# Graph attention on one core: the third score unit in a bank of the row maxima, a fourth mask written by VectorE, and the projection emptied first

### Which function is being tuned?

```python
h = jnp.maximum(_layernorm(x, axis=-1), 0.0)          # x: (16, 512, 256)
q = (h @ Wq + bq).reshape(b, n, H, HD)                # H = 8 heads, HD = 32
k = (h @ Wk + bk).reshape(b, n, H, HD)
v = (h @ Wv + bv).reshape(b, n, H, HD)
scores = jnp.einsum('bqhd,bkhd->bhqk', q, k) / jnp.sqrt(jnp.float32(HD))
scores = scores + (1.0 - adj)[None, None, :, :] * -1000000000.0   # adj: 512 x 512
attn = jax.nn.softmax(scores, axis=-1)
out = jnp.einsum('bhqk,bkhd->bqhd', attn, v).reshape(b, n, d)
return x + (out @ Wo + bo)
```

### What does the change do?

Three of a slot's four score units now alternate between the two banks `ps_prob`, and the third uses `ps_max[0]` once VectorE has taken the first row maximum there. The mask comes from ScalarE for the first and third unit, from a product for the second, and from VectorE for the fourth (a product before). VectorE empties the projection ahead of the slot's first maximum, and writes its mask after the second. ScalarE takes the fourth exponential in the next slot, after it has emptied the projection. In slots with group sums, the mask stands ahead of the transposed sums on VectorE. The transposes of the activations come one slot later, their normalisation is spread over three slots, and the first slot is -12.

```diff
--- before.py
+++ after.py
@@ -35,12 +35,13 @@
     SLOTS = 2 * TT
     MAX_AHEAD = 6
     PV_BEHIND = 2
-    FIRST_SLOT = -13
+    FIRST_SLOT = -12
     LAST_SLOT = SLOTS * (B + 1)
     JOBS = ("v0", "q1", "k1", "o0", "v1", "o1", "q0", "k0")
     JOB_OF = (1, 1, 1, -1, 1, -1, 2, 2)
-    H_AT = 3
+    H_AT = 4
     SUMS_BEHIND = 5
+    MATRIX_MASKS = (1,)
     WARM_UP = 40
     STEPS = 8
 
@@ -155,6 +156,7 @@
         max_rows_ready = sem("max_rows_ready")
         max_stacked = [sem(f"max_stacked{g}") for g in range(DT)]
         seeded = sem("seeded")
+        vector_seeded = sem("vector_seeded")
         scores_done = sem("scores_done")
         probs_ready = sem("probs_ready")
         added = sem("added")
@@ -193,13 +195,33 @@
                     return j, b
             return None, 0
 
+        def bank_of(q):
+
+            s, j = divmod(q, G)
+            return ps_max[0] if j == 2 else ps_prob[(3 * s + min(j, 2)) % 2]
+
+        def bank_user(q):
+
+            s, j = divmod(q, G)
+            if j == 2:
+                return q - G
+            s, i = divmod(3 * s + min(j, 2) - 2, 3)
+            return s * G + (0, 1, 3)[i]
+
         def by_matrix(q):
 
-            return q % 2 == 1 or q == 0
+            return q % G in MATRIX_MASKS or q < 2
+
+        def by_vector(q):
+
+            return q % G == G - 1
 
         def seeds(q):
 
-            return sum(not by_matrix(i) for i in range(q + 1))
+            return sum(not by_matrix(i) and not by_vector(i) for i in range(q + 1))
+
+        def vector_seeds(q):
+            return sum(by_vector(i) for i in range(q + 1))
 
         def group_summed(s):
 
@@ -391,6 +413,8 @@
                     wait(pe, job_hi[f"k{g}"], b + 1)
                 wait(pe, max_taken, (n * TT + t) * G)
 
+                if has_group((s - 1) // TT):
+                    wait(pe, probs_ready, (s - 1) * G + 3)
                 if group_summed(s - 1) is not None:
                     pe.wait_ge(sums_turned, group_summed(s - 1) + 1)
                 if half_h(s - 1):
@@ -444,17 +470,19 @@
                     return
                 b, g = divmod(n, DT)
                 q = s * G + j
-                dst = ps_prob[q % 2]
+                dst = bank_of(q)
                 if k == 0:
                     wait(pe, stacked[g][j], (b + 1) * 48)
                     if j == 0:
                         wait(pe, max_stacked[g], (b + 1) * 128)
                 if by_matrix(q):
-                    wait(pe, probs_ready, q - 1)
+                    wait(pe, probs_ready, bank_user(q) + 1)
                     if q == 0:
                         pe.wait_ge(maskT_ready, TT)
                         pe.wait_ge(pick_stacked, 16 * DT * TT)
                     pe.matmul(dst[:, :], mask_diag[:, :], maskT[:, k, :], start=True, stop=False)
+                elif by_vector(q):
+                    wait(pe, vector_seeded, vector_seeds(q))
                 else:
                     wait(pe, seeded, seeds(q))
 
@@ -587,6 +615,17 @@
                 dve.tensor_tensor_reduce(masked_out[j % 2][:, :], ps_max[j][:, :], mask[:, t, :], 1.0, -3e38, ALU.add, ALU.max,
                                          row_max[n % DT][:, t, j:j + 1]).then_inc(max_taken, 1)
 
+            def seed(s, j):
+
+                q = s * G + j
+                if not 0 <= q < GROUPS * TT * G:
+                    return
+                if q < G:
+                    dve.wait_ge(maskT_ready, TT)
+                wait(dve, probs_ready, bank_user(q) + 1)
+                dve.tensor_scalar(bank_of(q)[:, :], maskT[:, q // G % TT, :].bitcast(fp32), MASK_SCALE, None,
+                                  ALU.mult).then_inc(vector_seeded, 1)
+
             def low_maxima(s):
                 n = group_maxima(s)
                 if n is None:
@@ -698,17 +737,22 @@
 
             for s in range(FIRST_SLOT, LAST_SLOT):
                 take_out(s)
-                maximum(s, 0)
                 if s == -9:
                     dve.wait_ge(bias_ready, 1)
                 low_part(s)
+                maximum(s, 0)
                 maximum(s, 1)
-                invert(s)
-                maximum(s, 2)
-                low_maxima(s)
+                seed(s, 3)
+                if group_summed(s) is None:
+                    maximum(s, 2)
+                    low_maxima(s)
+                    maximum(s, 3)
+                else:
+                    invert(s)
+                    maximum(s, 2)
+                    maximum(s, 3)
+                    normalize(s)
                 low_h(s)
-                maximum(s, 3)
-                normalize(s)
                 layer_norm(s)
                 if s == -9:
                     weight_low("v", 3)
@@ -739,7 +783,7 @@
                     wait(act, attn_done, (n - 1) * TT + k + 1)
                 if j == 0 and n > 0:
                     wait(act, added, adds(n - 1, max(k, 1), G - 1))
-                act.activation(probsT[k][:, j, :], ps_prob[q % 2][:, :], ACT.Exp).then_inc(probs_ready, 1)
+                act.activation(probsT[k][:, j, :], bank_of(q)[:, :], ACT.Exp).then_inc(probs_ready, 1)
 
             def seed(s, j):
 
@@ -749,8 +793,12 @@
                 k = q // G % TT
                 if q < 4:
                     act.wait_ge(maskT_ready, TT)
-                wait(act, probs_ready, q - 1)
-                act.activation(ps_prob[q % 2][:, :], maskT[:, k, :].bitcast(fp32), ACT.Copy,
+                wait(act, probs_ready, bank_user(q) + 1)
+                if j == 2 and has_group((s + MAX_AHEAD) // TT):
+                    act.wait_ge(max_taken, (s + MAX_AHEAD) * G + 1)
+                if j == 2 and group_summed(s) is not None:
+                    act.wait_ge(sums_turned, group_summed(s) + 1)
+                act.activation(bank_of(q)[:, :], maskT[:, k, :].bitcast(fp32), ACT.Copy,
                                scale=MASK_SCALE).then_inc(seeded, 1)
 
             def high_part(s):
@@ -805,8 +853,8 @@
 
             def layer_norm(s):
                 b, f = s // SLOTS + 2, s % SLOTS
-                if has(b) and b > 0 and f in (1, 2):
-                    norm(b, (2 * f - 2, 2 * f - 1))
+                if has(b) and b > 0 and f in (1, 2, 3):
+                    norm(b, ((0,), (1,), (2, 3))[f - 1])
 
             weight_high("k")
             norm(0, range(TT))
@@ -819,15 +867,15 @@
             for s in range(FIRST_SLOT, LAST_SLOT):
                 high_part(s)
                 take_v(s)
+                seed(s, 0)
+                exponential(s - 1, 3)
                 exponential(s, 0)
                 seed(s, 2)
                 exponential(s, 1)
                 take_maxima(s)
                 high_h(s)
                 exponential(s, 2)
-                seed(s + 1, 0)
                 layer_norm(s)
-                exponential(s, 3)
                 if s in (-8, -7):
                     for k in ((0, 1) if s == -8 else (2, 3)):
                         act.wait_ge(adj_turned, k + 1)
```

### Where does the old version spend its time?

How to read it: one execution, slowest core, us unless ns; L and a number is a source line. 1 busy time by engine, 2 the same in 40 slices (tenths; PEclk the granted TensorE clock), 3 DMA queues, 4 the chain that set the end, 5 groups by cost and what they waited for, 6 DMA issues and landing times.

```text
span 797.0 us, 13174 instructions
## 1 busy us (share of the span) xinstructions
PE 694.3 (87%) x3805; PEld 382.1 (48%) x3805; DVE 525.2 (66%) x1447; ACT 551.2 (69%) x1000; POOL 561.1 (70%) x540
## 2 busy tenths in 40 slices
PE   5568898989899898989899898989899898998885
PEld 4434445545454544544455554545454555454332
DVE  2576676767677776766777676776777676776311
ACT  3317777787767687777777777777868778777660
POOL 3106686877868686897868687796868688778683
PEclk8979999999999999999999999999999999999996
DMA  5213444433244544333444443324454442333410
GB/s 171 68 41 83 109 109 123 123 89 106 76 113 108 135 110 112 107 83 88 106 134 109 123 123 93 107 80 105 107 136 109 123 118 54 105 84 98 107 54 26
DMA packets 64454, 80.83 MB, mean 101 GB/s; under 512 B 9216, under 2 KB 39296, under 8 KB 64384
## 3 DMA queue, kind: packets, MB, share of 16 engines
q1 hardware_dynamic: 64384, 79.99, 38.1%
HBM read 19.01 MB, written 8.39 MB: 34 GB/s over the span
## 4 chain that ended last, share of the span: by engine, by line
PE 40%; ACT 23%; issue 15%; DVE 10%; POOL 9%; ACTq 1%; SPq 1%; DMA 1%; POOLq 0%; DVEq 0%
ACT probsT L742 11%; PE ps_prob L461 9%; POOL sums L357 7%; PE ps_attn L425 7%; PE ps_job L509 6%; DVE parts L606 5%; PE ps_job L528 5%; ACT parts L766 4%; ACT normed L803 4%; PE ps_max L403 3%; DVE masked_out L587 3%; PE ps_max L437 3%; PE ps_prob L457 3%; PE ps_job L521 3%; ACT hT_hi L787 2%
## 5 line engine op out<-in xcount | busy, mean ns | idle before, releaser
L742 ACT ACTIVATE probsT<-ps_prob 128x512 f32<-128x512 f32 x512 | 303.2, 592 | 164.4 <-PE ps_prob L461 156.2
L587 DVE CUSTOM_DVE_ANT_0 masked_out<-ps_max,mask 128x512 f32<-128x512 f32 x512 | 332.6, 683 | 74.2 <-PE ps_max L403 74.2
L357 POOL TENSOR_TENSOR sums<-sums,probsT 128x512 f32<-128x512 f32 x256 | 319.4, 1288 | 2.3 <-ACT probsT L742 2.2
L357 POOL TENSOR_TENSOR sums<-probsT 128x512 f32<-128x512 f32 x128 | 160.9, 1284 | 119.2 <-ACT probsT L742 118.0
L461 PE MATMUL ps_prob<-stacks 104*128 104x512 f32 x512 | 225.1, 440 | 9.4 <-ACT ps_prob L753 7.7
L461 PEld LDWEIGHTS ps_prob<-stacks 104*128 104x128 f32 x512 | 96.9, 189 | 141.3 <-issue 109.4
L753 ACT ACTIVATE ps_prob<-maskT 128x512 f32<-128x512 f32 x255 | 153.9, 604 | 8.2
L425 PE MATMUL ps_attn<-probsT,v_sb 128*32 128x512 f32 x1024 | 137.9, 611 | 0.7 <-issue 0.7
L457 PE MATMUL ps_prob<-maskT,mask_diag 128*128 128x512 f32 x257 | 117.3, 457 | 2.1 <-DMA stacks<-max_rows 1.9
L528 PE MATMUL ps_job<-wo_raw,attnT 128*128 128x256 f32 x256 | 81.4, 405 | 20.8 <-DVE parts L606 17.3
L403 PE MATMUL ps_max<-parts 32*128 32x512 f32 x512 | 65.8, 501 | 17.9 <-DVE row_max L587 14.8
(11 more groups left out here) (74 smaller groups left out, 806.9 us busy)
## 6 DMA issues: line engine op xcount, KB each, us to landing
stacks<-parts SPq DMA_DIRECT2D x384, 128.0 KB, 2.6
y<-in_x_dram SPq DMA_DIRECT2D x16, 512.0 KB, 4.1
out_dram<-y SPq DMA_DIRECT2D x32, 256.0 KB, 2.2
x_in<-in_x_dram SPq DMA_DIRECT2D x15, 512.0 KB, 3.8
stacks<-max_rows SPq DMA_DIRECT2D x256, 8.0 KB
adj_raw<-in_adj_dram SPq DMA_DIRECT2D x1, 1024.0 KB, 7.6
x_in<-in_x_dram SPq DMA_DIRECT2D x4, 128.0 KB, 2.2
wq_raw<-in_L_gnn_Wq_dram SPq DMA_DIRECT2D x1, 256.0 KB, 3.6
```

Of the source, the lines that this page charges most:

```text
L357: pool.tensor_tensor(sums[g][:, j, :], first, probsT[k][:, j, :], ALU.add).then_inc(added, 1)
L587: dve.tensor_tensor_reduce(masked_out[j % 2][:, :], ps_max[j][:, :], mask[:, t, :], 1.0, -3e38, ALU.add, ALU.max, row_max[n % DT][:, t, j: ...
L742: act.activation(probsT[k][:, j, :], ps_prob[q % 2][:, :], ACT.Exp).then_inc(probs_ready, 1)
```

### How fast was the old version?

| | |
|---|---|
| Time, median of 3 runs | 796.02 us (793.48 to 802.11) |
| Profiled execution: its time, its span | 798.91 us, 797.0 us |
| TensorE matmul busy | 694.3 us, 87% of the span, 3805 instructions |
| VectorE busy | 525.2 us, 66% |
| ScalarE busy | 551.2 us, 69% |
| GpSimd busy | 561.1 us, 70% |
| Mean granted TensorE clock | 0.969 |
| Chain that ended last, by engine | PE 40%, ACT 23%, issue 15%, DVE 10%, POOL 9% |
| The chain's share in L457 (mask by product) | 3% |
| The chain's share in L766 and L606 (emptying q and k) | 4% and 5% |

### What was predicted before the run?

The prediction took a slot to be bounded by TensorE together with its waits. Saved products -12, earlier emptying of the projection's bank -28 and added VectorE masks +10 gave -30 us, or 766 us, range 744 to 790.

### What happened to the run time?

Slower: a run takes 4.1% more time than it did.

The changed kernel takes 830.61 us (829.63 to 831.42) against 797.97 us before: slower, ratio 1.041, 95% interval [1.0346, 1.0473]. Its profiled execution took 831.36 us, its span is 829.3 us.

What follows compares the result with a forecast made beforehand.

Steps and rivals of the forecast that it cites:

- fits in idle time: 128 masks added on VectorE, estimated 77 us at 66% load, mostly absorbed; 0.3 us allowed per slot with sums, 10 us.
- The saved products: On TensorE, 128 of 257 mask products go; half of their roughly 24 us in the chain, about 12 us, gained.
- The forecast's 604 ns for the mask: ScalarE's time for the same copy, used to estimate VectorE's 128 added masks at 77 us.
- The early emptying of the projection: TensorE waits less for the projection's bank, the fourth exponential's 0.58 us leaving; two thirds of 43 us, 28 us, gained.
- The way named for a slower result: VectorE's mask waits for the first exponential every slot, delaying two maxima and the next quad: about 833 us; slower chance 0.11.

### Why was the prediction wrong?

The forecast was 766 us, 30 us faster; measured were 830.61 us, 32.6 us slower. The main cause is VectorE's mask of the fourth unit: with that mask made by a product of TensorE again and all the rest of the change kept, the kernel takes 742.79 us, 87.8 us less. And most of this is the mask's place in the slots with group sums: with the sums transposed ahead of the mask, and nothing else moved, it takes 776.10 us, 54.5 us less. With the product, and a third maximum taken ahead of the sums, it takes 736.20 us, 0.921 of before; the kernel of 736.20 us below is this one. A batch has eight slots, of which the second and the sixth have group sums.

- **The step that failed: the added VectorE work "fits in idle time", at 0.3 us in each of the 32 slots with sums, 10 us in all.** In those slots the mask waits for the first exponential, which comes late because TensorE makes the sums ahead of the first unit. VectorE stood 1.70 us there in one such slot of the trace, and what others wait for was queued behind. First the transposed sums, and with them ScalarE's mask of the third unit, which shares their bank: TensorE waited 42.9 us for it, and 5.9 us with the sums ahead of the mask. Then the last two maxima and the activations' low part, which free the banks for the next slot's products: TensorE waited 50.6 us there, still 49.7 with the sums ahead of the mask, and 14.4 with the product. The slots grew from 5.74 and 5.98 us to 8.32 and 8.46 us. That is 5.06 us a batch, an estimated 81 us in 16 batches, where 10 us were allowed; the six other slots became 4.5 us a batch shorter. Whether the mask would have cost as much without the third unit in the sums' bank is not shown.
- **A second price was not in the sum at all: TensorE's clock.** Its idle time in these slots was followed by stretches at 1.2 GHz in the next slot: 126 us at the low level in the whole run against 49 us before, and 59 us with the sums ahead of the mask. With ten unused transposes put into the idle time of one of the two slots, the next slot stayed at 2.4 GHz in all 13 middle batches, where it had fallen in 7, and the kernel took 814.61 us, 16.0 us less, though it did more work; by that slot's mean, 5.64 us before and 4.80 with the transposes, an estimated 13 us of it lie there. The other slot's share is estimated from its mean of 5.84 us against 4.74 at the full clock: 1.1 us x 16 = 18 us. The Trainium skill, page "TensorE: Matmul & The Clock Gate", section "HAM oscillation — how this bites in real kernels", tells of TensorE waiting for data between bursts of products and starting each next burst throttled; the trace agrees in kind, though not each time: 0.73 of the full clock in the 6.25 us behind an 8.32 us slot in which TensorE was busy 5.63 us, and the full clock behind the same slot in 6 of 13 batches.
- **The saved products (12 us) brought no gain.** The forecast took half of the products' share of the chain as gained. Of the six slots without sums, VectorE's mask made three shorter by 0.10 to 0.23 us and three longer by 0.06 to 0.52. With VectorE's mask in three of the slots without sums the kernel took 743.09 us against 736.20 with products alone, since two of the slots that follow grew by 0.62 and 0.21 us: VectorE's mask takes 694 ns and pushes its maxima, where the product takes about 0.23 us of TensorE from start to start (350.87 to 351.10 us in the trace of the changed kernel). The forecast's 604 ns for the mask, ScalarE's time for the same copy, was 90 ns short. The Trainium skill, page "VectorE: DVE Perf Modes", section "Why PSUM operands drop a tier", says that a PSUM operand holds float32 to the engine's plain rate; the trace agrees, the mask into its bank takes 694 ns and the one VectorE operation of the same kind and shape from SBUF to SBUF (the scaling of `wq_raw`) 427 ns.
- **The early emptying of the projection was right in kind and not far off in size.** 28 us were forecast from ScalarE's fourth exponential no longer standing ahead of the emptying. TensorE's wait for that bank fell from 49.5 us (25.6 for q and k, 17.3 for o, 6.6 for v) to 6.0 us (4.4 for q and k, 1.6 for v). On the kernel of 736.20 us, ScalarE's fourth exponential back ahead of the emptying and VectorE's first maximum back ahead of the low part cost 6.3 us together, and ScalarE's mask of the next slot's first unit, put back ahead of that exponential, another 13.7 us: 20 us. The forecast named only the exponential; in this order of undoing, the mask in front of it was the larger part.
- **Three gains were not counted.** Undone one on top of the other, the third unit's bank cost 16.2 us, the transposes of the activations one slot later 15.0 us and VectorE's order (its fourth maximum ahead of the activations' low part, and a third maximum ahead of the sums that the change does not have) 12.2 us. The sizes hang on the order of undoing: alone, the first two cost 7.8 and 9.2 us. With the early emptying, but without the mask and without that third maximum, the change gains 55 us (742.79 us against 797.90 in the same runs); the mask took back 88.
- **The way named for a slower result had the right wait and not the right place.** It had the mask wait for the first exponential and hold back the last maxima in every slot, 833 us. That the number comes close is luck: six of eight slots became shorter, and the loss lies in the two with sums and in the clock behind them.

### What carries over to other kernels?

Before work is given to an engine with idle time, look at what stands behind it in that engine's order: an instruction that waits for a late event stops everything queued after it, whatever the engine's mean load. Price it in the kind of slot where its event comes last, not in the mean slot. And when a wait lets TensorE idle, look at the granted clock of the stretch behind it too; a few unused transposes there show cheaply whether the clock is part of the loss.

### What did the runs show of the hardware?

Unused work made the kernel faster: with ten transposes of 128x128 in one slot of a batch, 1.07 us of TensorE's busy time, it took 814.61 us instead of 830.61. No long standstill was needed for the clock to fall: in the slot ahead of the fall TensorE was busy 5.63 of 8.32 us, and its longest wait there was 1.33 us, for the third unit's bank. But the same slot, busy 5.62 of 8.31 us, was also followed by the full clock, in 6 of 13 batches; with 6.70 of 8.31 us the clock fell in none of 13. In the kernel with the sums ahead of the mask, slots of 7.27 and 7.42 us were followed by 4.80 and 4.74 us, at the full clock in 25 of 26 cases. VectorE took 694 ns to write 128x512 float32 numbers from SBUF into a bank, and 427 ns from SBUF to SBUF.
